# Non-local block in fp32r pairs: rounding of phi and g on ScalarE, and the squares of the second query block issued by one engine

### What is the reference?

```python
# x: (8, 256, 48, 48), so N = 2304 pixels; C_MID = 128
x_theta = conv1x1(x, w1, b1).reshape(B, -1, C_MID)     # a plain reshape of (128, 2304)
x_phi   = conv1x1(x, w2, b2).reshape(B, C_MID, -1)
x_g     = conv1x1(x, w3, b3).reshape(B, -1, C_MID)
att = softmax(einsum('bnc,bcm->bnm', x_theta, x_phi), axis=-1)
y   = einsum('bnm,bmc->bnc', att, x_g).reshape(B, C_MID, 48, 48)
out = x + conv1x1(y, w4, b4)
```

### Which lines change?

ScalarE rounds phi and g for all images but the first; VectorE (phi, first half), GpSimd (phi, second half, and g) only subtract. All 16 squares of the second query block are issued by ScalarE, two a tick, and SyncE issues only the 16 of the first block. On SyncE these now stand ahead of the load of g's first two parts.

```diff
-    MOVE_AT = {max(TURN_AT) + 1 + r * QUADS // 2 + i: (r, QUADS // 2 + i) for r in range(QUADS) for i in range(QUADS // 2)}
+    MOVE_AT = {max(TURN_AT) + 1 + i: [divmod(2 * i, QUADS), divmod(2 * i + 1, QUADS)] for i in range(QUADS * QUADS // 2)}
...
# SyncE
-            def move_squares(steps_before, s, q):
-                sp.wait_ge(span_turned, MOVED * PARTS * steps_before + (q + 1) * PARTS)
+            def move_squares(steps_before, s, q=0):
+                sp.wait_ge(span_turned, MOVED * PARTS * steps_before + PARTS)
                 for r in range(QUADS):
-                    for b in range(QUADS if q == 0 else QUADS // 2):
+                    for b in range(QUADS):
...
+                if has_next(s, last):
+                    move_squares(STEPS * n + s + 1, (s + 1) % STEPS)
                 if s == STEPS - 1 and not last:
                     load_g(n + 1, 0)
                     load_g(n + 1, 1)
-                if has_next(s, last):
-                    for q in range(MOVED):
-                        move_squares(STEPS * n + s + 1, (s + 1) % STEPS, q)
...
# GpSimd, split_g
-                pool.wait_ge(g_back[part], 16 * (n + 1))
-                nc.gpsimd.tensor_tensor(g_hi[:, cols], g_lo[:, cols].bitcast(F32), ones[:, 0, :],
-                                        ALU.mult).then_inc(g_rounded, 1)
+                if n == 0:
+                    pool.wait_ge(g_back[part], 16)
+                    nc.gpsimd.tensor_tensor(g_hi[:, cols], g_lo[:, cols].bitcast(F32), ones[:, 0, :],
+                                            ALU.mult).then_inc(g_rounded, 1)
...
# ScalarE
+            def round_phi(n, c):
+                cols = slice(c * COLS, (c + 1) * COLS)
+                act.wait_ge(phi_staged, STEPS * n + c + 1)
+                nc.scalar.activation(phi_hi[:, cols], phi[:, cols], ACT.Copy).then_inc(phi_rounded if c < HALF else phi2_rounded, 1)
+            def round_g(n, part):
+                cols = slice(part * COLS, (part + 1) * COLS)
+                act.wait_ge(g_back[part], 16 * (n + 1))
+                nc.scalar.activation(g_hi[:, cols], g_lo[:, cols].bitcast(F32), ACT.Copy).then_inc(g_rounded, 1)
...
                     if t in MOVE_AT and has_next(s, last):
-                        move_square(g_step + 1, (s + 1) % STEPS, *MOVE_AT[t])
+                        for r, b in MOVE_AT[t]:
+                            move_square(g_step + 1, (s + 1) % STEPS, r, b)
...
+                    if s == SPLIT_STEP and not last:
+                        for c in PHI_AT.get(t, ()):
+                            round_phi(n + 1, c)
+                    if s == STEPS - 1 and not last and t in SPLIT_G_AT:
+                        round_g(n + 1, SPLIT_G_AT.index(t))
+                    if s == 0 and not first and t + BLOCKS in SPLIT_G_AT:
+                        round_g(n, SPLIT_G_AT.index(t + BLOCKS))
...
# VectorE, split_phi: the cast to phi_hi stays only for n == 0
-                dve.wait_ge(phi_staged, STEPS * n + c + 1)
-                nc.vector.tensor_copy(phi_hi[:, cols], phi[:, cols]).then_inc(phi_rounded if c < HALF else phi2_rounded, 1)
+                if n == 0:
+                    dve.wait_ge(phi_staged, c + 1)
+                    nc.vector.tensor_copy(phi_hi[:, cols], phi[:, cols]).then_inc(phi_rounded if c < HALF else phi2_rounded, 1)
```

More of the change, by code:

```diff
@@ L91, in nonlocal_block @@
     X_AT = (3, 5)
-    MOVE_AT = {max(TURN_AT) + 1 + r * QUADS // 2 + i: (r, QUADS // 2 + i) for r in range(QUADS) for i in range(QUADS // 2)}
+    MOVE_AT = {max(TURN_AT) + 1 + i: [divmod(2 * i, QUADS), divmod(2 * i + 1, QUADS)] for i in range(QUADS * QUADS // 2)}
+    assert max(MOVE_AT) < BLOCKS
     FIRST_PROJ = [(c, part) for c in range(STEPS)
@@ L320, in _ @@
                 load_g(0, part, first=True)
-            for q in range(MOVED):
-                move_squares(0, 0, q)
+            move_squares(0, 0)
             def step(n, s, first=False, last=False):
@@ L654, in move_square @@
             def move_square(steps_before, s, r, b):
-                if (r, b) == MOVE_AT[min(MOVE_AT)]:
+                if (r, b) == (0, 0):
                     act.wait_ge(span_turned, MOVED * PARTS * (steps_before + 1))
@@ L690, in _ @@
                     exponentials(0, 0, q, part)
-            for r, b in MOVE_AT.values():
-                move_square(0, 0, r, b)
+            for r in range(QUADS):
+                for b in range(QUADS):
+                    move_square(0, 0, r, b)
             def step(n, s, first=False, last=False):
@@ L863, in step @@
                         for c in PHI_AT.get(t, ()):
-                            split_phi(n + 1, c)
+                            if c < HALF:
+                                split_phi(n + 1, c)
             run(step)
```

### What did one profiled run look like?

The page is one execution under the profiler, slowest core; times in us unless marked ns, Lnnn a source line. Parts: engine busy times, 40 slices in busy tenths (PEclk is TensorE's granted clock), DMA queues, the critical chain, the costliest instruction groups (busy, mean ns, idle before and its releaser), DMA issues.

```text
span 1457.3 us, 23661 instructions
## 1 busy us (share of the span) xinstructions
PE 1317.4 (90%) x7632; PEld 1243.1 (85%) x7632; DVE 1030.5 (71%) x2239; ACT 898.8 (62%) x2024; POOL 875.0 (60%) x691
## 2 busy tenths in 40 slices
PE   7799997999979998799988999889998999988996
PEld 7689987899879998799987999789987899878885
DVE  4766786667856788567776777777686766867782
ACT  3466665657655666466655667566656666656664
POOL 2466556766566655666556666477564765656444
PEclk9899999999999999999999999999999999999998
DMA  4455435553455444554545445444454455444443
GB/s 117 106 141 144 138 99 142 147 162 106 113 152 163 119 121 124 151 148 111 140 128 154 119 128 146 125 135 136 137 151 119 127 144 143 121 124 125 133 111 96
DMA packets 141081, 191.10 MB, mean 131 GB/s; under 512 B 29088, under 2 KB 91808, under 8 KB 140960
## 3 DMA queue, kind: packets, MB, share of 16 engines
q1 hardware_dynamic: 108512, 141.91, 35.9%
q10 hardware_dynamic: 32448, 47.67, 11.1%
HBM read 47.91 MB, written 28.31 MB: 52 GB/s over the span
## 4 chain that ended last, share of the span: by engine, by line
PE 39%; DVE 25%; POOL 13%; SPq 11%; issue 5%; ACT 4%; DMA 2%; ACTq 0%; POOLq 0%; DVEq 0%
SPq L278 11%; DVE quads L787 10%; DVE prob L758 7%; POOL pt_lo L410 7%; PE ps_s L436 6%; PE ps_s L437 6%; PE ps_s L438 6%; PE ps_y L436 4%; PE ps_s L444 4%; PE ps_y L438 4%; PE ps_y L437 4%; DVE pt_lo L780 2%; PE ps_t L559 2%; POOL x_hi L360 2%; POOL x_lo L365 2%
## 5 line engine op out<-in xcount | busy, mean ns | idle before, releaser
L410 POOL TENSOR_TENSOR pt_lo<-prob,pt_hi 128x512 fp32r<-128x512 f32 x432 | 557.0, 1294 | 479.2 <-ACT pt_hi L708 478.6
L758 DVE TENSOR_SCALAR_CACHE_REDUCE prob<-ps_s 128x768 f32<-128x768 f32 x432 | 406.3, 945 | 194.0 <-PE ps_s L438 122.2
L708 ACT ACTIVATE pt_hi<-prob 128x512 fp32r<-128x512 f32 x432 | 272.3, 630 | 237.8 <-DMA prob<-quads 119.2
L436 PE MATMUL ps_y<-pt_hi,g_hi 128*128 128x384 f32 x864 | 334.8, 388 | 83.7 <-POOL pt_lo L410 45.0
L632 ACT ACTIVATE prob<-prob,neg_max 128x768 f32<-128x768 f32 x432 | 404.7, 937 | 9.1 <-DVE neg_max L764 7.0
L704 ACT ACTIVATE pt_hi<-ps_t 128x256 fp32r<-128x256 f32 x432 | 165.5, 383 | 251.1 <-PE ps_t L559 211.0
L436 PE MATMUL ps_s<-phi_hi,th_hi 128*128 128x384 f32 x864 | 303.6, 351 | 16.8 <-DVE prob L758 11.2
L438 PE MATMUL ps_y<-pt_hi,g_lo 128*128 128x384 f32 x864 | 297.5, 344 | 0.0
L437 PE MATMUL ps_y<-pt_lo,g_hi 128*128 128x384 f32 x864 | 296.9, 344 | 0.0
L438 PE MATMUL ps_s<-phi_hi,th_lo 128*128 128x384 f32 x864 | 295.2, 342 | 0.0
L437 PE MATMUL ps_s<-phi_lo,th_hi 128*128 128x384 f32 x864 | 294.8, 341 | 0.0
(11 more groups left out here) (88 smaller groups left out, 1423.0 us busy)
## 6 DMA issues: line engine op xcount, KB each, us to landing
prob<-quads SPq DMA_DIRECT2D x1152, 72.0 KB, 2.1
prob<-quads ACTq DMA_DIRECT2D x384, 72.0 KB, 2.2
xc<-x SPq DMA_DIRECT2D x48, 384.0 KB, 4.7
res<-x SPq DMA_DIRECT2D x48, 384.0 KB, 3.7
out<-res ACTq DMA_DIRECT2D x47, 384.0 KB, 3.6
g_rows<-wf SPq DMA_DIRECT2D x48, 192.0 KB, 4.0
g_lo<-g_rows SPq DMA_DIRECT2D x48, 192.0 KB, 3.5
out<-res ACTq DMA_DIRECT2D x2, 192.0 KB, 1.9
```

The costliest lines, as they stand in the source:

```text
L410: nc.gpsimd.tensor_tensor(ring_moved(pt_lo, k), moved_pair(s, k), ring_moved(pt_hi, k).bitcast(F32), ALU.subtract).then_inc(lo0_ready, 1)
L436: nc.tensor.matmul(dst, w_pair[0], x_pair[0], start=begin, stop=False)
L708: nc.scalar.activation(ring_moved(pt_hi, k), moved_pair(s, k), ACT.Copy).then_inc(hi0_ready, 1)
L758: nc.vector.tensor_scalar(prob[:, s % 2, q, part * 2 * UNIT:(part + 1) * 2 * UNIT].rearrange("p (u c) -> p u c", u=2), ps_s[:, at:at + 2, ...
```

### How long did it take before?

| | before |
|---|---|
| median of 3 runs | 1457.55 us (1456.96 to 1458.84) |
| the profiled execution: time, span | 1459.05 us, 1457.3 us |
| TensorE matmuls busy | 1317.4 us (90%) |
| VectorE busy | 1030.5 us (71%) |
| ScalarE busy | 898.8 us (62%) |
| GpSimd busy | 875.0 us (60%) |
| chain that ended last | PE 39%, DVE 25%, POOL 13%, SyncE's queue 11%, issue 5%, ACT 4% |
| squares issued by SyncE | 1152, 2.1 us from issue to landing |
| squares issued by ScalarE | 384, 2.2 us from issue to landing |

### What was predicted before the run?

TensorE was taken to pace the kernel except at a few places, the change of image worst. About -23 us there, -10 us from relief and +20 us in short steps sum to -13 us: 1445 us, range 1424 to 1468.

### Faster or slower?

New time over old: 1.0178, so slower.

The change makes the kernel slower: 1484.28 us (1482.89 to 1486.52, four runs) against 1458.19 us beside it. The ratio is 1.0178, 95% interval 1.0159 to 1.0197. The profiled execution spans 1481.1 us, 23.8 us more than before.

The account below looks back on a forecast made before the run.

Parts of the forecast that it names:

- The gain at the change of image: SyncE's squares start about 4 us sooner, pt_hi 2.3 us sooner, TensorE's low-clock time falls about 1 us; seven changes: about -23 us.
- The relief of VectorE and GpSimd: GpSimd loses four g_hi (1 us per image), VectorE six casts in the phi-splitting step (nothing to 1 us); together -10 us.
- the three short steps per image: ScalarE ends its squares about 1.5 us later than SyncE did; 0.5 to 1.5 us lost per short step, about +20 us.
- long steps hide that: In long steps, ScalarE's later squares and last pt_hi were claimed to be hidden; no loss counted there.
- the last pt_hi of a step would come 2 to 3 us later: On ScalarE in every step: squares end about 1.5 us later and the last pt_hi come 2 to 3 us later.
- The case that I named for slower: ScalarE's queue paces every step: 1 us in each of 47 steps, less 33 gained, about 1472 us; chance of slower 0.28.

### Why was the forecast wrong?

The forecast was 1445 us, a gain of 13: 23 us won at the changes of image, 10 us by relieving VectorE and GpSimd, and 20 us lost to ScalarE's longer run of issues. The kernel took 1484 us against 1458. The main cause is the eight squares per step that went from SyncE to ScalarE. With everything else as after and only these eight back on SyncE the kernel took 1428.6 us, and moving them alone, on top of the better order, raised 1433.0 to 1481.7 us.

**The gain at the change of image: right in its mechanism, 23 us counted, 15 us there in this kernel.** I had SyncE start its squares 4 us earlier and end sooner, and the pt_hi that waits for all squares (ScalarE's rounding of the transposed probabilities) start 2.3 us earlier. In the change of image that I read SyncE did start 3.5 us earlier, 5.8 us ahead of ScalarE's first square and not 2.3. But that pt_hi started only 1.0 us earlier, 14.5 us behind ScalarE's first square against 15.5, in the mean of the seven changes of image. ScalarE's sixteen issues lasted 10.5 us, as counted; the landing behind them was mis-sized: 2.2 us counted, 4.2 us for the last square in the change of image that I read. The step went from 31.0 to 28.8 us. With the load of g's first parts put behind the first block's squares on SyncE and nothing else changed, ScalarE still issuing 8 squares, the kernel took 1433.0 us against 1458.3, a gain of 25.3, with that pt_hi 2.7 us earlier and the step at 27.0 us. So the gain is the order on SyncE alone, and the doubled issues on ScalarE, which I had put in its account, gave about half of it back.

**The relief of VectorE and GpSimd: right in sign, about 10 us counted, 6.4 us measured.** With the rounding moved alone the kernel took 1451.9 us. Step 0 gained 1.0 us per image, as counted, and step 4 gained 0.7. But step 5, the one with the change of image, lost 1.1 us, a part of it because a rounding of g now stands in ScalarE's stream ahead of the copy of y_t that TensorE waits for (0.4 us later in the change of image that I read), a place that I hadn't looked at. On top of the doubled issues nothing of the gain was left: 1484.3 us with the rounding moved, 1481.7 us without, with intervals of the ratio that overlap.

**The step that failed: "in the three short steps per image I count 0.5 to 1.5 us each: about +20 us", and "long steps hide that".** The runs show about 49 us: 1481.7 us with ScalarE issuing 16 squares a step, less 1433.0 with 8, both with the better order and without the rounding. By the step lengths of these two kernels the three short steps lose 0.9, 1.5 and 1.9 us per image, 30 us in all. The long steps 1 and 4 don't hide it, but lose 0.8 and 0.7 us, another 10 us. The steps of the last image, which have no projections and which I hadn't counted, lose 1.1 to 2.9 us each in its steps 1 to 4 (25.1 to 27.8 us in step 1), about 9 us. (The two profiled executions differ by 52.3 us, of which 3.3 lie ahead of the first of these steps.)

I had seen that the last pt_hi of a step would come 2 to 3 us later (measured behind ScalarE's first square: 1.8 us in step 3, 3.4 us in steps 0 and 5), but took the slack from the moved squares: how late pt_hi of tick 1 may start before y_t is late. The tighter path is another. The last pt_hi of the step feeds GpSimd's last pt_lo, that frees prob for VectorE's first copy of scores, and VectorE's sixth transpose, some 17 us later, is what ScalarE's next squares wait for. In step 3, before the change, this loop was 9.8 us on one side (first square to first copy) and 16.7 us at its shortest on the other (first copy to next first square, as in steps 1 and 5), 26.5 us in a step of 27.0. It had half a microsecond of slack. The first side grew to 11.6 us, and the step to 28.5. In the last image, which has no projections, there was no slack at all: 8.5 and 16.7 us in a step of 25.1, then 11.2 and 16.7 us in a step of 27.9. VectorE's wait for GpSimd's pt_lo at a step's start, 71.6 us over 32 times, was in the waits before and I passed over it.

The test that settles it added eight small DMAs per step on ScalarE to the 1433.0 us kernel, with data that no one reads. It took 1471.7 us (ratio to the kernel before 1.0084 against 0.9825). So 2.6 of the 3.3 points come with issues alone. The spare ones also delay the real squares among them, but ScalarE waited for landed squares for only 26.6 us there, against 103.1 us in the 1433.0 us kernel, so it isn't late landing that cost the time. In a step of the last image the pt_hi that needs all squares started 11.1 us behind the first square with the spare DMAs and without, and still the step took 27.7 and not 25.1 us. The rest, 0.7 point, was not separated. Issuing the last eight squares behind the step's last pt_hi took 1551.7 us: in steps 1 and 2 it put them in front of the copy of g's projection, which then waited 4.65 us. But in the last image, where nothing is projected, the same edit shortened a step from 27.9 to 26.5 us, with the pt_hi that needs all squares starting no sooner behind the first one (12.1 us against 11.9).

The case that I named for slower, ScalarE's queue pacing every step, is close to what happened, at 1484 and not 1472 us: the queue is one part of a loop through GpSimd and VectorE, and step 2 kept its 30.5 us. The Trainium skill, in "DMA: Bandwidth & Descriptors" under "Issuing engines are not separate DMA queues", says that initiating DMAs on several engines only saves the sequencer's time for initiating them. The trace agrees in that the median landing times hardly moved with the issuer (2.1 us on SyncE, 2.3 us on ScalarE); where sixteen squares followed one another on ScalarE, in the change of image that I read, the median was 3.4 us against 2.2 us before, and why isn't isolated. The section calls that time usually small. It is so here too, about 0.6 us each, but paid on an engine with other work behind it, eight a step cost 3.3 points.

### What carries over to other kernels?

Count an engine's load as busy time plus its DMA issues, and put issues on the engine that has nothing else in its stream. When work is added to an engine, follow its last product in the step around the whole loop, through the buffer that it frees and back to what starts the engine's next step, and compare the loop's length with the step; the slack of one consumer says nothing of the others. And take a change of several parts apart: here the order on one queue was worth 1.7%, the rounding 0.5%, and one part lost 3.3%.

### What was unexpected in the hardware?

VectorE's phi_lo, the same 128x384 subtraction of two operands in SBUF, took less than half the time after the change (1.25 to 0.56 us in the median). Instructions on phi_lo, before (x count: min/median/max ns, first and last start us):

```profile
L750 DVE TENSOR_TENSOR phi_lo<-phi,phi_hi x24: 559/1252/1520, 15.7 to 1262.9; 128x384 fp32r<-128x384 f32 x24
```

And after:

```profile
L772 DVE TENSOR_TENSOR phi_lo<-phi,phi_hi x24: 558/559/1243, 16.0 to 1282.0; 128x384 fp32r<-128x384 f32 x24
```

Two of GpSimd's instructions in step 4 of the kernel before, from its timeline (start us, duration, what):

```profile
729.96 1.39 POOL L410 TENSOR_TENSOR pt_lo<-prob,pt_hi 128x512 fp32r<-128x512 f32 x1
732.12 1.06 POOL L379 TENSOR_TENSOR phi_lo<-phi,phi_hi 128x384 fp32r<-128x384 f32 x1 [0.77 <-DVE phi_hi L747]
```

And VectorE's phi_lo in the same stretch of that kernel:

```profile
730.25 1.52 DVE L750 TENSOR_TENSOR phi_lo<-phi,phi_hi 128x384 fp32r<-128x384 f32 x1
...
732.34 1.25 DVE L750 TENSOR_TENSOR phi_lo<-phi,phi_hi 128x384 fp32r<-128x384 f32 x1
```

Both long ones begin while GpSimd works on operands in SBUF and end 0.4 us after it (731.77 against 731.35, 733.59 against 733.18). In the same stretch of the kernel after, the three on VectorE start at 739.32, 742.05 and 744.53, when GpSimd is idle, and take 0.56 us. The Trainium skill, in "SBUF — State Buffer" under "Who interferes with whom", says that a VectorE instruction with two inputs in SBUF contends with a GpSimd instruction that reads SBUF. The trace agrees. So what counts is when the two engines meet, and not who rounds: with the rounding alone moved the median was 0.75 us.

The meeting can also get worse. VectorE's cast of th_hi (128x384, SBUF to SBUF) rose from 18.8 to 29.7 us in all (48 times, mean 0.39 to 0.62 us); with the squares alone moved it took 29.6 us, and with the rounding alone 18.8. In the stretch above one of them took 1.14 us from 736.99, beside a pt_lo of GpSimd from 736.62 to 737.91, against 0.36 us at 726.71 in the kernel before, when GpSimd was idle. VectorE's busy time fell by 24.4 us (1030.5 to 1006.1): about 20 us by the casts of phi_hi that left it and 16 us by the shorter phi_lo, less 11 us by the longer th_hi; that adds up to about 26 us, and the rest is overlap and small differences.

The time that an issue takes doesn't follow the bytes. The medians are 0.50 us for a load of x (384 KB, SyncE), 0.59 us for a square on SyncE and 0.61 us on ScalarE (72 KB, in the kernel with only the squares moved), and 0.61 us for a spare DMA of 16 KB. A square's issue on ScalarE took 0.53 us in the kernel before, where one is issued a tick.
